# Mixer of a graph transformer: edge counts spread over feed-forward steps, first weights loaded earlier, input rows added inside the last layer

## What was changed

Four things are done. (1) The buffer of destination indices holds nine tiles; GpSimd fetches tiles 0 to 8 ahead of the edge rows, tiles 9 to 17 at group 20 and tiles 18 to 24 at group 40. VectorE counts one tile after each `down_added` of the first nine tiles of layers 0, 1 and 2, and turns the counts into edge numbers in layer 3. (2) The first attention weights are loaded during the first normalisation, and the mixer doesn't wait for them. (3) The bias of the graph attention is added to the mixer's last `b2` and no longer in the combination. (4) In its last layer the mixer reloads the input rows once the keys' buffer is free and adds its result to them tile by tile; the phase `add_to` goes.

```diff
-NEAR = 5
+NEAR = 9
+NEAR_AHEAD = {0: 0, 20: 1, 40: 2}
...
             pool.wait_ge(g["located"], 1)
-            for t in range(NT):
-                if t and t % NEAR == 0:
-
-                    gate(pool, s_near, t // NEAR, s_passed)
-                pool.indirect_dma_start(near[:, t % NEAR, :], None, io["dst_tiles"],
-                                        bass.IndirectOffsetOnAxis(ap=g["tile_at"][:, t:t + 1], axis=0)).then_inc(g["nearby"], 16)
             for n in range(GROUPS):
+                if n in NEAR_AHEAD:
+                    first_t = NEAR_AHEAD[n] * NEAR
+                    if first_t:
+
+                        gate(pool, s_near, NEAR_AHEAD[n], s_passed)
+                    for t in range(first_t, min(NT, first_t + NEAR)):
+                        pool.indirect_dma_start(near[:, t % NEAR, :], None, io["dst_tiles"],
+                                                bass.IndirectOffsetOnAxis(ap=g["tile_at"][:, t:t + 1], axis=0)).then_inc(g["nearby"], 16)
...
-            sp.dma_start(lnp[:, :, :, :], io["mix_ln"].rearrange("l p n a -> p l n a")).then_inc(s["lnp"], 16)
-            load_attention(sp, 0)
             load_forward(sp, 0)
             sp.dma_start(ids[:, :], io["ids"]).then_inc(s_ids, 16)
+            sp.dma_start(gnn_bias[:, :], io["gnn_bias"].partition_broadcast(P)).then_inc(s["gnn_bias"], 16)
...
-            sp.wait_ge(s["g"], DEPTH)
-            sp.dma_start(kr[:, :, :], io["x"].rearrange("(t p) f -> p t f", p=P)).then_inc(s["saved_x"], 16)
-            sp.wait_ge(s["saved_x"], 16)
...
+                else:
+                    act.wait_ge(s["g"], DEPTH)
+                    act.wait_ge(s["acc"], SUM_STEPS * DEPTH)
+                    act.dma_start(kr[:, :, :], io["x"].rearrange("(t p) f -> p t f", p=P)).then_inc(s["x"], 16)
...
                 v.tensor_tensor(S[:, t, :], S[:, t, :], pd[:, bank, 0:D], ALU.add).then_inc(s["m_added"], 1)
+                v.wait_ge(s["m_added"], layer * NT + t + 1)
                 if more:
-                    v.wait_ge(s["m_added"], layer * NT + t + 1)
                     statistics(st1, mv1, t)
+                else:
+                    if t == 0:
+                        v.wait_ge(s["x"], 16)
+                    v.tensor_tensor(kr[:, t, :], kr[:, t, :], S[:, t, :], ALU.add).then_inc(s["joined"], 1)
+
+            def count_edges(t):
+
+
+                if t == 0:
+                    v.wait_ge(s_ids, 16)
+                if t % NEAR == 0:
+                    v.wait_ge(g["nearby"], 16 * min(NT, t + NEAR))
+                v.tensor_copy(near_f[:, :], near[:, t % NEAR, :]).then_inc(s_count, 1)
+                v.wait_ge(s_count, 3 * t + 1)
+                v.tensor_scalar(near_junk[:, 0, :], near_f[:, :], ids[:, t:t + 1], None, ALU.is_le, ALU.add,
+                                accum_out=upto[:, t:t + 1]).then_inc(s_count, 1)
+                v.tensor_scalar(near_junk[:, 1, :], near_f[:, :], ids[:, t:t + 1], None, ALU.is_lt, ALU.add,
+                                accum_out=under[:, t:t + 1]).then_inc(s_count, 1)
+                v.wait_ge(s_count, 3 * t + 3)
+                if t % NEAR == NEAR - 1:
+                    v.sem_inc(s_near, 1)
...
+                if not more:
+                    v.wait_ge(s["gnn_bias"], 16)
+                    v.tensor_tensor(b2[:, :], b2[:, :], gnn_bias[:, :], ALU.add).then_inc(s["biased"], 1)
+                    v.wait_ge(s["biased"], 1)
                 bias_on(b2, 0, "n2", layer * NT + U)
...
-                if layer == 0:
+                if layer * NEAR >= NT:
                     first_edges()
...
                         down_added(layer, k, j, more)
+                        if layer * NEAR + k * U + j < min(NT, (layer + 1) * NEAR):
+                            count_edges(layer * NEAR + k * U + j)
...
-                if layer == 0:
-                    step(v.tensor_tensor(X[:, at, :], X[:, at, :], biasrow[:, None, :].to_broadcast([P, U, D]), ALU.add))
...
-            norm(nc, "norm0", X, XN, HT, g["ident"])
...
+                norm(nc, "norm0", X, XN, HT, g["ident"],
+                     ahead=attention + [(lnp[:, :, :, :], io["mix_ln"].rearrange("l p n a -> p l n a")),
+                                        (bo[:, :], io["bo"][0:1, :].partition_broadcast(P))])
...
-        add_to(nc, X, XN)
```

More of the change, by code:

```diff
@@ L725, in combine @@
         den, rden = ph.sb("den", [P, U, H]), ph.sb("rden", [P, U, H])
-        biasrow = ph.sb("biasrow", [P, D])
         p_t = ph.ps("p_t", [P, 512])
@@ L736, in combine @@
                  (prev_i[:, :], io["prev_f"]), (dstx_i[:, :], io["dst_fx"]), (prevx_i[:, :], io["prev_fx"]),
-                 (iota[:, :], io["iota"].partition_broadcast(FQ)),
-                 (biasrow[:, :], io["gnn_bias"].partition_broadcast(P))]
+                 (iota[:, :], io["iota"].partition_broadcast(FQ))]
         @block.sync
@@ L917, in pre_at, with mixer @@
     return base + 2 + (group if group <= 2 or layer == DEPTH - 1 else 2 * group - 2)
-def mixer(nc, io, g, S, kr, turned, spare, tables):
+def mixer(nc, io, g, S, kr, turned, spare, tables, ready):
     table, rows_out = tables
     with Phase(nc, "mix") as ph:
-        lnp = ph.sb("lnp", [P, DEPTH, 4, HALF])
-        wq, wk, wv, wo = (ph.sb(n, [P, HALF, D]) for n in ("wq", "wk", "wv", "wo"))
+        lnp, wq, wk, wv, wo, bo = ready
         wvg, M = ph.sb("wvg", [P, HALF, D]), ph.sb("M", [P, HALF, D])
-        bo, b2 = ph.sb("bo", [P, D]), ph.sb("b2", [P, D])
+        b2, gnn_bias = ph.sb("b2", [P, D]), ph.sb("gnn_bias", [P, D])
         w1, w2, b1 = ph.sb("w1", [P, HALF, FF]), ph.sb("w2", [P, FC, D]), ph.sb("b1", [P, FC])
@@ L946, in mixer @@
         pu, pd, pt = ph.ps("u", [P, 4, 512]), ph.ps("d", [P, 2, 512]), ph.ps("t", [P, 2, 512])
-        names = ("lnp wa wm n1 n2 t1 t2 h1 h2 k kr top kmT kcol kmB kbc bv bvc bb m2 m2c wvg q qmax qs qexp qsum qrec qn "
-                 "tq qt low ek acc ksT rk g gT ctx ctxm m mo o o_added up hid down m_added st mv var std rstd pre ones saved_x")
+        names = ("wa wm n1 n2 t1 t2 h1 h2 k kr top kmT kcol kmB kbc bv bvc bb m2 m2c wvg q qmax qs qexp qsum qrec qn "
+                 "tq qt low ek acc ksT rk g gT ctx ctxm m mo o o_added up hid down m_added st mv var std rstd pre ones x gnn_bias biased joined")
         s = {n: ph.sem(n) for n in names.split()}
@@ L1131, in _ @@
             keys_so_far, turned_so_far = [0], [0]
-            pe.wait_ge(s["wa"], 16 * ATTN_LOADS)
             for t in range(NT):
@@ L1142, in _ @@
                 if not layer:
-                    pe.wait_ge(s["lnp"], 16)
                     pe.wait_ge(s["ones"], 1)
@@ L1206, in _ @@
                             if k == 1 and j == 0:
-                                pe.wait_ge(s["wa"], 16 * ATTN_LOADS * (layer + 2))
+                                pe.wait_ge(s["wa"], 16 * ATTN_LOADS * (layer + 1))
                             keys(layer + 1, (k - 1) * U + j)
@@ L1270, in gelus @@
                                    bias=b1[:, f:f + 1]).then_inc(s["hid"], 1)
-            act.wait_ge(s["lnp"], 16)
             for n in range(NB):
@@ L1281, in _ @@
                 more = layer + 1 < DEPTH
-                act.wait_ge(s["wa"], 16 * ATTN_LOADS * (layer + 1))
+                if layer:
+                    act.wait_ge(s["wa"], 16 * ATTN_LOADS * layer)
                 for i in range(HALF):
@@ L1455, in down_added @@
                 v.tensor_tensor(S[:, t, :], S[:, t, :], pd[:, bank, 0:D], ALU.add).then_inc(s["m_added"], 1)
+                v.wait_ge(s["m_added"], layer * NT + t + 1)
                 if more:
-                    v.wait_ge(s["m_added"], layer * NT + t + 1)
                     statistics(st1, mv1, t)
-            def first_edges():
[L1463 to L1477, removed]
@@ L1479, in first_edges @@
+            def first_edges():
+                n = 3 * NT
                 v.scalar_tensor_tensor(first_e[:, :], g["tile_of"][:, :], float(EP), under[:, :], ALU.mult, ALU.add).then_inc(s_count, 1)
@@ L1494, in _ @@
             spread(None, 0)
-            v.wait_ge(s["wa"], 16 * ATTN_LOADS)
             for n in range(NB):
@@ L1587, in _ @@
                     if n1 is not None and n1 < NB - 1:
-                        v.wait_ge(s["wa"], 16 * ATTN_LOADS * (layer + 2))
+                        v.wait_ge(s["wa"], 16 * ATTN_LOADS * (layer + 1))
                         bias_on(bo, n1, "n1", (layer + 1) * NT + (n1 + 1) * U)
[L1592 to L1602, removed]
 def logits_by_expert(pe, act, wr, br, ones, turned, ident, by_expert, p_e, p_l, s_ones, s_e8, s_byexp, s_l):
@@ L2734, in build @@
         src_rows1 = dram("src_rows1", [(NG + 2) * GE, ROW])
[L2735 to L2740, removed]
-            norm(nc, "norm0", X, XN, HT, g["ident"])
-            gnn_table(nc, io, g, 0, HT, table0, None, parts_of, attr_parts)
@@ L2743, in build @@
[L2743 to L2746, removed]
+        with ExitStack() as early:
+            lnp = sb("mix_lnp", [P, DEPTH, 4, HALF], to=early)
```

(17 more changed lines are left out.)

## What the kernel has to compute

```python
xn = _layernorm(x, axis=-1)
x = x + _L0_gnn_ref(xn, ..., edge_index) + _L0_mix_ref(xn[None], ...)[0]
...
def _forward(x, ...):                      # the mixer, DEPTH = 4
    for i in range(DEPTH):
        h = _layernorm(x, ln1_g[i], ln1_b[i])
        x = x + _linear_attn(h, Wq[i], Wk[i], Wv[i], Wo[i], bo[i])
        h = _layernorm(x, ln2_g[i], ln2_b[i])
        x = x + (jax.nn.gelu(h @ W1[i] + b1[i], approximate=False) @ W2[i] + b2[i])
    return x
...
out = jax.ops.segment_sum(h_src * attn[..., None], dst, num_segments=n)
return out.reshape(n, H * D) + bias        # the graph attention ends like this
```

## The kernel as it stood

| | |
|---|---|
| time, median of 3 (range) | 4902.58 us (4897.33 to 4902.94) |
| the profiled execution: its time, its span | 4895.04 us, 4893.3 us |
| busy share of the span: TensorE, VectorE, GpSimd, ScalarE | 75%, 50%, 38%, 33% |
| in the mixer VectorE waits for `mix_ps_d` of L1127 (down projection) | 360.2 us in 99 waits |
| in the mixer GpSimd waits at L994 for VectorE's L1477 | 192.0 us in 4 waits, longest 171.0 us |

### One profiled run, no edit

One profiled execution on the slowest core, in us unless ns is written; L12 is line 12 of the kernel. 1 busy time (PEld: TensorE's weight loads), 2 busy tenths in 40 slices (PEclk: granted clock), 3 DMA queues, 4 the chain that ended last, 5 costly groups with the idle time before them and its releaser, 6 DMA issues. The chain is left out here.

```text
span 4893.3 us, 57172 instructions
## 1 busy us (share of the span) xinstructions
PE 3683.4 (75%) x16622; PEld 2719.7 (56%) x16622; DVE 2441.7 (50%) x5321; ACT 1631.0 (33%) x3919; POOL 1851.9 (38%) x1842
## 2 busy tenths in 40 slices
PE   3759899898995676642799699668855555479998
PEld 3548677687773444421799577433334343347776
DVE  5743643645418999774000301687845555543333
ACT  2324344344334444401344233103213333023333
POOL 0047777777730000023111001777757777300000
PEclk8979999999996777766899899899967777689999
DMA  6036776767689999911799645666678888410000
GB/s 191 10 87 210 232 226 223 229 212 227 219 149 309 342 340 342 333 43 45 296 345 345 226 140 158 206 210 208 220 177 254 267 252 259 99 61 0 0 0 26
DMA packets 665012, 944.31 MB, mean 193 GB/s; under 512 B 81741, under 2 KB 595922, under 8 KB 657322
## 3 DMA queue, kind: packets, MB, share of 16 engines
q1 hardware_dynamic: 575330, 734.83, 46.0%
q0 software_dynamic: 80992, 196.78, 15.1%
q10 hardware_dynamic: 8496, 10.24, 0.6%
HBM read 597.90 MB, written 345.05 MB: 193 GB/s over the span
## 5 line engine op out<-in xcount | busy, mean ns | idle before, releaser
L554 PE MATMUL edges_ps_p_o<-edges_msg,edges_same 128*128 128x264 f32 x1600 | 568.5, 530 | 0.1
L554 PEld LDWEIGHTS edges_ps_p_o<-edges_msg,edges_same 128*128 128x128 f32 x1600 | 425.3, 273 | 127.6 <-issue 19.4
L1003 POOL DMA_INDIRECT mix_gathered<-table,idx_dst x416 | 419.7, 1009 | 141.8 <-issue 126.1
L533 POOL DMA_INDIRECT edges_rows_dst<-dtable,idx_dst x400 | 415.8, 1040 | 143.8 <-issue 125.7
L1003 POOL DMA_INDIRECT mix_gathered<-table,idx_src x416 | 417.2, 1003 | 134.3 <-issue 126.4
L595 ACT ACTIVATE edges_out<-edges_ps_p_o 128x264 f32<-128x264 f32 x800 | 311.8, 390 | 214.9 <-PE edges_ps_p_o L554 195.9
L1127 PE MATMUL mix_ps_d<-mix_w,mix_hid 128*128 128x256 f32 x1600 | 362.8, 380 | 0.0
L1110 PE MATMUL mix_ps_u<-HT_m,mix_w 128*128 128x384 f32 (+1 forms) x1280 | 354.0, 435 | 0.0
L1127 PEld LDWEIGHTS mix_ps_d<-mix_w,mix_hid 128*128 128x128 f32 x1600 | 297.9, 191 | 37.0
L2655 ACT ACTIVATE experts_h<-experts_ps_p,experts_bias,experts_scale 128x256 f32<-128x256 f32 (+1 forms) x320 | 197.4, 617 | 318.2 <-PE experts_ps_p L2607 230.4
L1110 PEld LDWEIGHTS mix_ps_u<-HT_m,mix_w 128*128 128x128 f32 x1280 | 246.0, 192 | 98.3
(11 more groups left out here) (389 smaller groups left out, 7357.3 us busy)
## 6 DMA issues: line engine op xcount, KB each, us to landing
moe_w<-in_moe_blob SPq DMA_DIRECT2D x56, 2182.0 KB, 10.1
edges_rows_src<-src_rows SPq DMA_DIRECT2D x104, 1088.0 KB, 6.1
sums<-edges_out SPq DMA_DIRECT2D x100, 1088.0 KB, 7.0
src_rows<-mix_gathered SPq DMA_DIRECT2D x52, 1088.0 KB, 5.2
dst_rows<-mix_gathered SPq DMA_DIRECT2D x52, 1088.0 KB, 5.2
edges_rows_dst<-dst_rows SPq DMA_DIRECT2D x52, 1088.0 KB, 8.8
edges_dstb<-in_dst_row SPq DMA_DIRECT2D x104, 512.0 KB, 6.1
table<-table_rows SPq DMA_DIRECT2D x45, 680.0 KB, 3.4
```

The lines of the kernel that those rows point to most:

```text
L533: pool.indirect_dma_start(Gd[n % 2][:, c, :], None, dst_from, bass.IndirectOffsetOnAxis(ap=g["dst1"][:, at:at + 1], axis=0)).then_inc(s_ds ...
L554: pe.matmul(p_o[0:EP, c % SLOTS_O, 0:MSG], same[b][:, c, :], msg[b][:, c, :], start=True, stop=True).then_inc(s_sum, 1)
L1003: pool.indirect_dma_start(got_rows[side][n % 2][:, c, :], None, table, bass.IndirectOffsetOnAxis(ap=g[name][:, at:at + 1], axis=0)).then_i ...
```

## On the chip

About level: a run takes 0.28% less time than it did.

The changed kernel takes 4886.68 us (median of 7 runs, 4878.04 to 4898.08) against 4899.23 us before (7 runs, 4895.43 to 4903.47): a ratio of 0.9972, 95% interval 0.9961 to 0.9984. That is 12.5 us less. Predicted were 4886 us, which was 16 us less than the 4902.58 us known then.

The account below looks back on a forecast made before the run. The layers set the mixer's end, with GpSimd's row gathers beside them; layer 0's stall returns in layer 2. Sum: -50 - 4 + 50 + 3 - 15.5 = about -16 us, giving 4886 us, range 4862 to 4898.

Parts of the forecast that it names:

- The gathers' pace and the moment of asking: Layer 2: gathers of about 1.31 us bring the last index tiles at about 970 us, VectorE asks at about 917; wait about 50.
- The wait for index tiles in layer 1: Layer 1 asks at about 590 us for tiles fetched by 545 us, so no wait there.
- The part outside the layers: Five bias additions of 1.49 us in the combination and a phase of about 8 us with its barrier: 15 to 16 us saved.
- The early load of the weights: Mixer's start: up to 5.98 us of waiting for weights removed, perhaps paid for partly in the normalisation; summed as -4 and +3.
- The counts: Counting edges on VectorE, under 1 us a tile, hides behind the down products of the layers.
- The way to a slower kernel: Gathers slowed by three attention stages reach group 40 thirty us later, normalisation grows by 5: 4915 us; over 0.2% slower: 0.06.

## Looking back

### Why the prediction was right

**The main cause.** The kernel became only about 12 us faster, since the stall that the change takes out of the mixer's first layer comes back in its third at the same size: TensorE stood idle for 50.15 us in layer 0 before, and for 54.48 us in layer 2 after, and the mixer ends at 1467.4 us where it ended at 1467.5. VectorE counts in tiles of indices that GpSimd fetches, and GpSimd fetches the last seven behind 40 groups of row gathers, 640 indirect DMAs of 1.32 us each. It reaches them at 969 us. The layers, no longer held in layer 0, ask for them at 916 us. Two experiments show that the place of these fetches holds the mixer's end: with the fetches ahead of group 34 of the gathers the wait vanished and the kernel took 4839.38 us (a smaller wait, of 13.8 us of VectorE for the reloaded input rows, came up in the last layer), and with them ahead of group 46 TensorE's wait was 179.5 us and the kernel took 5005.24 us in one run. With the counting alone put back as it was, the kernel took 4884.21 us against the 4886.68 us of the whole change. So the 12.5 us come from outside the mixer: the phase that went gave 8.0 us and the bias additions 4.6 us by the traces.

**The gathers' pace and the moment of asking** were forecast from the trace of before: tiles there at about 970 us, asked for at about 917 us, a wait of about 50 us. Measured: tiles there at 979.7, asked for at 916.4, TensorE idle 54.5 us. The gathers began 6 us later than the 108 us forecast, mostly by the mixer's later start (below), and 5 us came from a pace that the sum took as 1.31 us, though the rows that it was read from give 1.32; the landing was 2 us quicker. That the forecast of 4886 us was met to within a microsecond is in part luck: 16 us were taken off a time of 4902.58 us, while the change saved 12.5 us of the 4899.23 us measured beside it.

**The wait for index tiles in layer 1** was forecast not to come, and VectorE's waits for these tiles after the change are a single one, the one in layer 2.

**The part outside the layers** was summed as 15.5 us and is 12.6. The addition of the mixer's rows, a phase that went, gave 8.0 us, as forecast. What was mis-sized is the five bias additions, counted with their full 1.49 us each because VectorE set the combination's pace: they gave 4.6 us. With 1.5 us less on VectorE a group takes 13.69 us and no longer 14.87, and then TensorE's product of about 10 us plus the 3.7 us that it waits for VectorE to empty its single PSUM buffer set the pace; ahead of the last group VectorE waits 3.52 us for it, where it waited 1.62 us before. A saving on the pacing engine counts in full only up to the next engine's time.

**The early load of the weights** was put at about 1 us gained in all: 4 us of the 5.98 us of waiting counted as removed, 3 us paid back in the normalisation. It was paid back nearly in full there: the layers start their normalised rows at 107.58 us and before the change at 108.14 us, since the next phase's first load is issued at 49.27 and no longer at 44.48 us and the mixer is entered 5.6 us later. The weights are issued in the same queue behind a store of 7196 KB, whose landing took 32.0 us, and the first of them takes 14.24 us to issue and 22.6 us to land. The Trainium skill says under "DMA: Bandwidth & Descriptors", Queues, rings and completion order, that on each DMA engine the descriptors of a queue are consumed in ring order; the trace fits that, with those 22.6 us for 256 KB where a load of the same size took 2.8 us once the store was through, but it doesn't tell this order from a shared bandwidth. What the prediction didn't see: since GpSimd's chain from the mixer's start now paces its end, the later start is passed on. With the weights loaded in the mixer again, the mixer ended at 1461.2 us, 6.2 us earlier, in the trace of the one execution that was taken; its time of 4883.9 us lies within the scatter.

**The counts** hide behind the down products, as forecast: the 25 down products of a layer take 190.5 us from first to last with nine counts among them (layers 0 and 1 after the change) and 190.5 us with none (layers 1 and 2 before).

**The way to a slower kernel**, gathers slowed by three attention stages, did not come true: their mean pace stayed at 1.32 us.

### What to carry to other kernels

When work that waits for another engine is spread over later steps, put the other engine's request by the time at which its own queue gets there, counted from its start in instructions, and compare that with the moment of asking, which moves earlier by all that the change saves. Here six groups of 21 us between an early enough place and the chosen one were worth 47 us of 4887. A chain that was off the critical path takes it over when the other one is shortened; from then on whatever delays its start counts. And the next wait can lie close behind: with the fetches early enough, the reload of the input rows came too late for the last layer, by 13.8 us of VectorE's time and about 7 us of the layer's.

### What was not expected of the hardware

By TensorE's clock, a wait of TensorE costs a little more than its length. Stretches of the changed kernel around the wait in layer 2 (from:to, length, busy us and instructions of TensorE, its weight loads, VectorE, ScalarE and GpSimd, then the granted clock, the DMA share and GB/s):

```profile
900.00:916.00 16.00, 16.00 (x61) 11.02 (x60) 8.15 (x20) 7.25 (x13) 12.35 (x12) 1.00 0.71 234
...
940.00:960.00 20.00, 0.00 (x0) 0.00 (x0) 0.00 (x0) 0.00 (x0) 15.13 (x17) 0.50 0.70 223
...
981.00:984.00 3.00, 2.77 (x8) 2.22 (x9) 2.79 (x12) 0.23 (x1) 2.15 (x3) 0.50 0.42 118
984.00:988.00 4.00, 4.00 (x20) 3.54 (x19) 1.18 (x5) 0.58 (x2) 3.02 (x4) 0.99 0.38 104
```

In these rows the granted clock is 1.00 (2.4 GHz) while TensorE works, 0.50 (1.2 GHz) while it idles, and still 0.50 in the first 3 us after it resumes: four matmuls take 2.07 us there and 1.03 us six microseconds later. It is at full rate from 984 us on, so the wait of 54 us costs a microsecond or two more in this way: layer 2's 25 down products took 246.6 us and not 190.5, which is 56.1 us more with 54.48 us of idle time. The wait in layer 0 before the change had the same slow first matmuls, four in 2.08 us, so the clock is no difference between the two kernels. The Trainium skill says under "TensorE: Matmul & The Clock Gate", Part 1, that the throttled state is the default and activity releases it; the trace agrees with these 0.50 and 1.00.

The second edges phase, the same code in all six kernels, took from 592.2 to 603.2 us in six profiled executions. What makes the difference stays open; it is nearly as large as the whole gain of the change, which therefore shows in medians and not in single runs.
